# Pair products in spans of 128 rows, one second factor for five tiles, and g moved into the weights

**Profiler page.** One profiled execution on the slowest core, in us unless ns is written; L12 is line 12 of the kernel. 1 busy time (PEld: TensorE's weight loads), 2 busy tenths in 40 slices (PEclk: granted clock), 3 DMA queues, 4 the chain that ended last, 5 costly groups with the idle time before them and its releaser, 6 DMA issues. The chain is left out here.

```text
span 1094.5 us, 12919 instructions
## 1 busy us (share of the span) xinstructions
PE 937.1 (86%) x3730; PEld 683.2 (62%) x3730; DVE 825.0 (75%) x3258; ACT 190.8 (17%) x719; POOL 288.1 (26%) x312
## 2 busy tenths in 40 slices
PE   0575889999999999999999999999999998885212
PEld 0254547677677777777777777677777676653212
DVE  4860998987977444439999954598899688889874
ACT  2533250414514000000000000000000000006543
POOL 7777727556630000000000000000000002224874
PEclk9788899999999999999999999999999999998555
DMA  8645987989855436998999995799999999998993
GB/s 254 223 116 159 311 306 271 313 307 313 316 188 164 143 126 190 413 414 296 404 408 412 417 378 172 244 363 391 356 376 408 399 390 408 407 404 330 426 427 160
DMA packets 102757, 342.07 MB, mean 313 GB/s; under 512 B 10787, under 2 KB 65325, under 8 KB 92446
## 3 DMA queue, kind: packets, MB, share of 16 engines
q1 hardware_dynamic: 88974, 308.45, 73.7%
q0 software_dynamic: 9600, 30.73, 9.3%
q10 hardware_dynamic: 4112, 2.06, 0.7%
HBM read 338.22 MB, written 2.98 MB: 312 GB/s over the span
## 5 line engine op out<-in xcount | busy, mean ns | idle before, releaser
L969 PE MATMUL acc<-raw,cross 125*128 125x300 f32 x2872 | 754.9, 420 | 35.2 <-DVE cross L642 30.2
L969 PEld LDWEIGHTS acc<-raw,cross 125*128 125x128 f32 x2872 | 539.3, 190 | 237.0 <-DVE cross L642 40.5
L642 DVE SCALAR_TENSOR_TENSOR cross<-first,g,second 125x128 f32<-125x128 f32 (+1 forms) x946 | 364.6, 424 | 151.8 <-PE acc L969 112.7
L536 POOL DMA_INDIRECT stream<-in_pair,idx x200 | 203.8, 1019 | 106.9 <-issue 58.2
L551 POOL TENSOR_TENSOR stream<-stream,o 128x300 f32<-128x300 f32 x63 | 50.2, 828 | 661.0 <-DMA stream<-in_lab 654.6
L691 DVE CUSTOM_DVE_ANT_0 stream<-stream,xp 128x300 f32<-128x300 f32 x497 | 196.1, 460 | 8.8 <-DMA stream<-in_lab 8.5
L585 DVE SCALAR_TENSOR_TENSOR junk<-stream,wsc 128x300 f32<-128x300 f32 x400 | 169.2, 465 | 16.4 <-DMA stream<-in_pair,idx 16.4
L928 PE MATMUL xp<-stream,early 128*128 128x301 f32 x400 | 111.7, 429 | 10.1 <-DVE early L617 10.1
L928 PEld LDWEIGHTS xp<-stream,early 128*128 128x128 f32 x400 | 77.8, 195 | 39.1 <-DVE early L617 12.5
L723 ACT ACTIVATE xp<-stream 128x300 f32<-128x300 f32 x200 | 84.8, 424 | 53.3 <-DMA stream<-in_pair,idx 38.2
L812 ACT ACTIVATE f7s<-acc 128x300 f32<-128x300 f32 x4 | 1.7, 421 | 435.3 <-PE acc L969 435.3
(11 more groups left out here) (81 smaller groups left out, 276.1 us busy)
## 6 DMA issues: line engine op xcount, KB each, us to landing
raw<-in_w SPq DMA_DIRECT2D x158, 900.0 KB, 7.4
stream<-in_lab SPq DMA_DIRECT2D x56, 1500.0 KB, 10.9
second<-h_rows SPq DMA_DIRECT2D x82, 256.0 KB, 9.4
early<-in_lab SPq DMA_DIRECT2D x9, 1500.0 KB, 11.7
spare<-in_lab SPq DMA_DIRECT2D x9, 1500.0 KB, 12.1
second<-h_rows SPq DMA_DIRECT2D x76, 128.0 KB, 6.2
raw<-in_lab SPq DMA_DIRECT2D x4, 1500.0 KB, 25.8
stream<-in_pair,idx POOLq DMA_INDIRECT x200, 5.0
```

The costliest lines, as they stand in the source:

```text
L536: pool.indirect_dma_start(stream[:, slot(j, n), 0:E], None, a[f"pair_{n}"], bass.IndirectOffsetOnAxis(idx[:, j * FP + n:j * FP + n + 1], 0))\
L642: dve.scalar_tensor_tensor(chunks(cross[0:TP, x % CR, 0:(hi - lo) * P]), first[0:TP, lo:hi, k, :], g[0:TP, TR * r + k:TR * r + k + 1], chu ...
L969: ins = pe.matmul(acc[:, t, 0:E], cross[0:TP, x % CR, (t - lo) * P:(t - lo + 1) * P], raw[0:TP, v % RAWS, n * E:(n + 1) * E], start=False, ...
```

**Old kernel.**

| quantity | value |
|---|---|
| time, median of 3 runs | 1098.95 us (1097.67 to 1100.88) |
| the profiled execution: time, span | 1096.29 us, 1094.5 us |
| PE busy | 937.1 us (86%) |
| DVE busy | 825.0 us (75%) |
| ACT busy | 190.8 us (17%) |
| POOL busy | 288.1 us (26%) |
| HBM read | 338.22 MB; all moved at 313 GB/s mean |
| pair matmuls (L969) | 112.2 to 992.8 us |
| loads of `w7` (`raw<-in_w`) | 158 of 900 KB |
| loads of `second` | 82 of 256 KB, 76 of 128 KB |
| label loads | 80 of 1500 KB |

**Task.**

```python
q1 = _attn_pool(x, mask, w1, b1, w2)
q2 = _attn_pool(x, mask, w3, b3, w4)
h = jnp.concatenate([q1, q2], axis=1) @ w5 + b5
f6 = h @ w6 + b6
iu, ju = jnp.triu_indices(E, k=1)                 # E = 300
g = (v @ v.T)[iu, ju]
cross = h[:, iu] * h[:, ju] * g
f7 = cross @ w7 + b7                              # w7: 44850 x 300
out8 = jnp.concatenate([f6, f7], axis=1) @ w8 + b8
z = jnp.einsum('bu,bku->bk', out8, label_embedding)   # 512 x 200 x 300 labels
...                                               # top: 216 -> 512 -> 256 -> 1
```

**Modification.** Pair tiles have 128 pairs instead of 125. A unit (window) is five tiles that share one second factor; 69 windows and two last units, put together from shorter runs, make 355 tiles for a batch tile instead of 359. A load of `w7` is now five tiles (750 KB) in five buffers; there are 194 visits instead of 158. `second` holds one row block for each window and is loaded for two windows at once (three buffers). The copies of `h` repeated five times in `h_rows` are gone. VectorE makes all five tiles by one multiply of `first` with the broadcast second factor; `g` is no longer in it. ScalarE multiplies the loaded `w7` tiles by `g` in place, two visits ahead, and TensorE waits for that. Where a visit serves one batch tile and the attention still runs, ScalarE scales three tiles of five and VectorE takes `g` with the other two. ScalarE's attention steps are now placed between these by a dictionary, as the others' are. The label chunks stand 13 and then 20 tiles apart, instead of 14 and 22.

```diff
-DG, TP = 5, 125
+DG = 5
-JOIN, ALONE = 34, 38
+JOIN, ALONE = 44, 48
-RAWS = 4
-CR = 8
+RAWS = 5
+CR = 5
+SR = 3
+def scaled(v):
+    u, lo, hi = VISITS[v]
+    return 3 if u < WN and hi - lo == 1 and ENDS[v] <= BUSY else tiles_of(u)
...
-            size = 9 if j < 2 * AHEAD else 11 if x < TH * JOIN - 8 else 6
+            size = 9 if j < 2 * AHEAD else 13
...
-        x = later(x, 14 if c < 2 * LC else 22) if c % LC else max(later(DONE[t], 18), later(x, 14))
+        x = later(x, 13 if c < 2 * LC else 20) if c % LC else max(later(DONE[t], 18), later(x, 14))
...
             def cross_tile(x):
-                dve.scalar_tensor_tensor(chunks(cross[0:TP, x % CR, 0:(hi - lo) * P]), first[0:TP, lo:hi, k, :],
-                                         g[0:TP, TR * r + k:TR * r + k + 1],
-                                         chunks(second[0:TP, v % RAWS, again, 0:(hi - lo) * P]), ALU.mult, ALU.mult)\
-                    .then_inc(s_cr, 1)
+                    other, n = second[:, f % SR, sub, (t - lo) * P:(t - lo + 1) * P], scaled(v)
+                    ins = dve.tensor_tensor(cross[:, x % CR, 0:n, :], first[:, t, DG * s:DG * s + n, :],
+                                            other.unsqueeze(1).broadcast_to([P, n, P]), ALU.mult)
+                    for k in range(n, DG):
+                        ins = dve.scalar_tensor_tensor(cross[:, x % CR, k, :], first[:, t, DG * s + k, :],
+                                                       g[:, DG * u + k:DG * u + k + 1], other, ALU.mult, ALU.mult)
+                    ins.then_inc(s_cr, 1)
...
+            def scale(v):
+                u = VISITS[v][0]
+                act.wait_ge(s_raw[v % RAWS], 16 * (v // RAWS + 1))
+                for k in range(scaled(v)):
+                    tile = raw[0:rows_of(u, k), v % RAWS, k * E:(k + 1) * E]
+                    act.activation(tile, tile, ACT.Copy, scale=g[0:rows_of(u, k), DG * u + k:DG * u + k + 1])\
+                        .then_inc(s_sc, 1)
...
             for x in range(len(TILES)):
+                v, t = TILES[x]
+                if t == VISITS[v][1] and v + LEAD < len(VISITS):      # LEAD = 2
+                    scale(v + LEAD)
+                for step, j, b in SCALAR.get(x, ()):
...
             def multiply(x):
-                if n == 0:
-                    pe.wait_ge(s_raw[v % RAWS], 16 * (v // RAWS + 1))
                 pe.wait_ge(s_cr, x + 1)
-                for t in range(lo, hi):
-                    ins = pe.matmul(acc[:, t, 0:E], cross[0:TP, x % CR, (t - lo) * P:(t - lo + 1) * P],
-                                    raw[0:TP, v % RAWS, n * E:(n + 1) * E], start=False, stop=x == DONE[t],
+                for k in range(tiles_of(u)):
+                    if t == lo and k < scaled(v):
+                        pe.wait_ge(s_sc, SCALED[v] + k + 1)
+                    rows = rows_of(u, k)
+                    ins = pe.matmul(acc[:, t, 0:E], cross[0:rows, x % CR, k, :], raw[0:rows, v % RAWS, k * E:(k + 1) * E],
```

More of the change, by code:

```diff
@@ L43 @@
-TH = TR // 2
-RAWS = 4
-CR = 8
[L46 to L59, removed]
+LEFT, PERIOD = 2 * P, 45
@@ new lines, with tiles_of @@
+WINDOWS = [(s, DG * (r + 1) + P * s) for r in range(ROUNDS) for s in range(2)]
+WINDOWS += [(2, LEFT + DG * (m + 1)) for m in range(PERIOD // DG)]
+KINDS = 3
+RUN, RIM, ARC = 25, 10, 12
+EDGE = LEFT + P - 2 * PERIOD
+LAST = [[(0, 140), (0, 145), (0, 150), (1, 91), (1, 103)], [(0, 140), (0, 145), (0, 150), (1, 115), (1, 127)]]
+LAST_ROW = [LEFT, LEFT + RUN]
+WN = len(WINDOWS)
+UNITS_OF_W7 = WN + len(LAST)
+HD = 464
+assert LEFT + 2 * RUN - 1 + E // 2 < HD and ROUNDS * DG * 2 == E
+def tiles_of(u):
+    return DG if u < WN else len(LAST[u - WN])
@@ new lines, in rows_of, with alone @@
+def rows_of(u, k):
+    return P if u < WN else (RUN * DG, RIM * ARC)[LAST[u - WN][k][0]]
+JOIN, ALONE = 44, 48
+def alone(t):
+    return [(WN + n, t, t + 1) for n in range(len(LAST))]
+VISITS = ([(u, 0, 1) for u in range(JOIN)] + [(u, 0, 2) for u in range(JOIN, WN)] + alone(0)
+          + [(u, 1, 3) for u in range(JOIN)] + alone(1)
+          + [(u, 2, 3) for u in range(JOIN, ALONE)] + [(u, 2, 4) for u in range(ALONE, WN)] + alone(2)
+          + [(u, 3, 4) for u in range(ALONE)] + alone(3))
@@ new lines @@
+RAWS = 5
+CR = 5
+SR = 3
+TILES = [(v, t) for v, (_, lo, hi) in enumerate(VISITS) for t in range(lo, hi)]
+ENDS = np.cumsum([hi - lo for _, lo, hi in VISITS]).tolist()
+BEGUN = np.concatenate([[0], np.cumsum([tiles_of(VISITS[v][0]) for v, _ in TILES])])
+DONE = [max(x for x, (_, n) in enumerate(TILES) if n == t) for t in range(BT)]
+FILLS, FILL_OF = [], {}
+for v, visit in enumerate(VISITS):
+    u = visit[0]
+    if u % 2 and u < WN and VISITS[v - 1] == (u - 1,) + visit[1:]:
+        FILLS[-1].append(v)
+    else:
+        FILLS.append([v])
+    FILL_OF[v] = (len(FILLS) - 1, len(FILLS[-1]) - 1)
@@ L62, in later, with fill_parts, fill_count, place @@
+def fill_parts(f):
+    return 1 if VISITS[FILLS[f][0]][0] < WN else 2
+def fill_count(f):
+    return 16 * sum(fill_parts(n) for n in range(f % SR, f + 1, SR))
 def later(x, n):
     return int(np.searchsorted(BEGUN, BEGUN[min(x, len(TILES))] + n))
+def place(m):
+    return int(np.searchsorted(BEGUN, m, "right")) - 1
 GB = 64
@@ L85 @@
 ORDER = BIG + tuple(f for f in range(F) if f not in BIG)
[L88 to L96, removed]
-def pair_order():
[L101 to L108, removed]
+def pair_order():
+    p = np.arange(P)
+    row = np.zeros((2, UNITS_OF_W7, DG, P), int)
+    for u in range(UNITS_OF_W7):
+        for k in range(tiles_of(u)):
+            if u < WN:
+                s, begin = WINDOWS[u]
+                row[0, u, k] = k + (P * s + p if s < 2 else LEFT + p % PERIOD)
+                row[1, u, k] = begin + p
+            else:
+                kind, step = LAST[u - WN][k]
+                if kind == 0:
+                    n = LAST_ROW[u - WN] + p // DG
+                    row[0, u, k], row[1, u, k] = n + p % DG, n + step
+                else:
+                    n = EDGE + p // ARC
+                    row[0, u, k], row[1, u, k] = n, n + step + p % ARC
+    i, j = row % E
+    there, seen = np.zeros(i.shape, bool), np.zeros((E, E), bool)
+    for u in range(UNITS_OF_W7):
+        for k in range(tiles_of(u)):
+            for n in range(rows_of(u, k)):
+                lo, hi = sorted((i[u, k, n], j[u, k, n]))
+                there[u, k, n] = lo < hi and not seen[lo, hi]
+                seen[lo, hi] = True
+    assert there.sum() == PAIRS
+    return i, j, there
 def label_slot(c):
@@ L149, in divided @@
         vector(x, "rden", j, 0)
+        scalar(x, "q", j, 0)
         tensor(later(x, 8), "transpose", j, 0)
+        scalar(later(x, 8), "qT", j, 0)
         if j % 2:
             tensor(later(x, 16), "h", j // 2, 0)
[L154 removed]
+            scalar(later(x, 16), "h", j // 2, 0)
+    m = 0
     for j in range(AHEAD, GROUPS):
         for b in range(NB):
[L157 removed]
+            size = 9 if j < 2 * AHEAD else 13
             for n in range(GN):
[L159 to L160 removed]
+                vector(place(m + n * size // GN), "score", j, b * GN + n)
+            half, m = m + size // 2, m + size
+            end = place(m - 1)
+            scalar(end, "abs", j, b)
+            if b == NB - 1:
+                scalar(end, "exp", j, 0)
             if j == AHEAD:
@@ L163, in place_attention @@
             if b == 0:
-                vector(x - 1, "max", j - 1, 0)
+                maximum(end, j - 1)
             if b == 1:
-                weighed(x - 1, j - 1, 0)
+                weighed(end, j - 1, 0)
             if b in (2, 3):
-                weighed(x - 2, j - 1, 2 * b - 3)
-                weighed(x - 1, j - 1, 2 * b - 2)
+                weighed(place(half), j - 1, 2 * b - 3)
+                weighed(end, j - 1, 2 * b - 2)
             if b == 4:
-                divided(x - 1, j - 1)
+                divided(end, j - 1)
     j = GROUPS - 1
-    vector(later(x, 4), "max", j, 0)
+    x = place(m)
+    maximum(later(x, 4), j)
     for b in range(NB):
@@ L179 @@
 place_attention()
+BUSY = max(SCALAR)
+def scaled(v):
+    u, lo, hi = VISITS[v]
+    return 3 if u < WN and hi - lo == 1 and ENDS[v] <= BUSY else tiles_of(u)
+SCALED = np.concatenate([[0], np.cumsum([scaled(v) for v in range(len(VISITS))])]).tolist()
 H_AT = {t: min(x for x, steps in TENSOR.items() if ("h", t, 0) in steps) for t in range(1, BT)}
@@ L268, in build @@
         ones = sb("ones", [1, P])
+        side = sb("side", [P, 1])
+        wsc = sb("wsc", [P, 2, E + 1])
+        room = sb("room", [P, 10 * P])
+        last = room[:, :].rearrange("p (k b) -> p k b", b=P)
+        junk = room[:, 0:2 * E].rearrange("p (n e) -> p n e", n=2)
+        sa, es, pr = (room[:, 2 * E + 4 * FP * n:2 * E + 4 * FP * (n + 1)].rearrange("p (a s n) -> p a s n", a=2, s=2)
+                      for n in range(3))
         ids = sb("ids", [P, GROUPS * FP], I32)
         idx = sb("idx", [P, GROUPS * FP], I32)
[L271 to L278, removed]
```

(113 more changed lines are left out.)

196 lines of the change are left out of this document (80 added, 116 removed).

**Effect.** Change in run time: +0.75%.

The changed kernel takes 1107.93 us (median of 4 runs, 1104.44 to 1108.23) where the kernel before takes 1098.41 us. The ratio is 1.0075, with a 95% interval of 1.0049 to 1.0101: it became slower, by some 8 us by this ratio (9.5 us between the two medians). The profiled execution of the changed kernel took 1104.44 us, its span is 1102.4 us; it is the fastest of its four runs, so differences of the two traces (7.9 us of span) show a little less than the timed ones.

A forecast was written before the change was run, and what follows sets the result against it. The prediction took TensorE as the pace from first to last pair tile, with DMA engines binding near the end of the pairs. It summed 1099 - 8 - 6 - 3 - 1 = 1081 us and said 1082, range 1070 to 1096.

The forecast's parts named there:

- 8 us come off this path whatever else happens: First to last pair tile, TensorE setting the pace: four tiles fewer for each of four batch tiles, 16 tiles, save 8 us.
- the 0 to 2 us that the forecast gave to VectorE's shorter work: Stretch before 200 us, beside the attention: VectorE's cheaper work on five tiles, not the pace there, gives only 0 to 2 us.
- 6 us of the idle time won: Near the end of the pairs, DMA engines full: fewer bytes a tile win 6 of TensorE's 11.6 us idle time.
- 3 us for one label chunk more: Before the tail of about 100 us: one label chunk more is done by then, saving 3 us.
- ScalarE fits, with little room: Single visits: ScalarE's five multiplies take 2.2 us, within the 2.5 us TensorE needs for the five tiles.
- the rival of 30 us: In-order ScalarE holds scaled weights back 0.3 us in each of some 100 single visits, ending at 1112 us; slower given 0.11.

**Why the prediction was wrong.**

The forecast was 1082 us with a range of 1070 to 1096, and 0.83 for faster. Measured were 1107.93 us against 1098.41, a ratio of 1.0075 (1.0049 to 1.0101).

**The main cause: after the second batch tile's sum it is the loads that decide when the kernel ends, and all the saved TensorE work lies there; and at that sum the changed kernel arrives 9 us late.** In one profiled execution each, the time from the second batch tile's finished sum to the end of the span is 398.4 us in the kernel before (514 pair tiles follow) and 397.3 us in the changed one (490 follow). It stayed between 395.1 and 399.3 us in five variants of the changed kernel: with small loads spread out, with the label chunks 12.5 tiles apart on average, with both, with ScalarE's multiplies left out, and with ScalarE taking the finished sum first. It moved only when bytes were taken away: with 24 MB less of weights loaded after that sum, and everything else as it was, it was 372.3 us, TensorE's waits from the third sum on to the fourth fell from 19.0 to 0.5 us, and the kernel took 1083.01 us (ratio 0.985, 0.9834 to 0.9867). TensorE does not wait for loads in all of that time. From the second to the third sum it is busy for 134.0 of 137.5 us, and the DMA engines move 349 GB/s; from the third to the fourth they move 395 GB/s, and TensorE idles.

**"8 us come off this path whatever else happens."** The forecast took TensorE for the pace from the first pair tile to the last and put down four tiles fewer for each batch tile as time won. This is the step that failed first. The number is right (16 tiles of 0.505 us), the place is wrong. The new visit list puts 930 pair tiles before the second sum, where there were 922, and 490 behind it, where there were 514. So TensorE got 4 us more work before that sum and 12 us less behind it. There the tiles moved too: 46 fewer lie between the second and the third sum (240 for 286), which came 137.5 us apart instead of 158.5, and 22 more between the third and the fourth (250 for 228), together with 14 label chunks instead of 10, where the DMA engines are full; these came 154.2 us apart instead of 139.1. With the tail 4.7 us longer, some 1 us was left of it all. A table of tiles and chunks between the handovers, made from the visit lists of both kernels, would have shown where the work goes.

**The 9 us before the second sum.** They add up from the trace: the first pair matmul starts 5.7 us sooner (106.6 instead of 112.2 us), for which the prediction had no term; eight more tiles cost 4.0 us; and 10.7 us are lost in between (598.6 us from the first pair to the second sum against 583.9, less the 4.0). Of the first, some 3 us belong to the change: the wait of TensorE right before that matmul is 10.5 to 11.5 us in the seven profiles with the new layout and 13.9 us before. The rest may be chance, since the first pair starts from 106.6 to 111.3 us in them. That the wait is shorter because the repeated copies of `h` are no longer written and read is likely and was not tested.

What is lost in between shows as two kinds of waits. TensorE's waits for VectorE's products beside the attention, up to 205 us and without the one before the first pair, are 9.5 us in all, where they were 4.2: the 0 to 2 us that the forecast gave to VectorE's shorter work do not show. And a stall of 1.42 + 10.88 us stands at the handover from the first batch tile to the second, where the kernel before had no wait of this kind. There the queue of SyncE issues no weights for 13.3 us (435.3 to 448.7 us): the new last units need ten small loads, whose issue alone takes 7.9 us. The prediction has no term for these small loads, neither for their issue nor for their moment. The changed kernel also has less room there: by the two schedules, 60 pair tiles lie between the last attention step and the first batch tile's sum (420 to 480), where there were 132 (382 to 514), and the first of the eight label loads of 1500 KB fall into it.

Spreading the ten loads did not help: TensorE then waited 13.5 us for VectorE, which waited for the last of them, behind label loads, and the kernel took 1110.76 us. With ScalarE taking the finished sum before it scales the next weights, the wait at the handover was 4.6 us instead of 10.9, and the stretch from the first pair to the second sum took 593.9 us instead of 598.6; without ScalarE's multiplies it took 593.4 us. So some 5 of the 10.7 us go with ScalarE, which holds the finished sum back behind late weights. This rests on single profiles, though two others that leave this part alone (another label distance, fewer weight bytes behind it) took 598.9 and 599.9 us: the kernel with the sum taken first took 1104.48 us (1.0046, 1.0029 to 1.0063), not clearly less than the changed one. The rest is not separated; it is likely that the time to bring in weights, last factors and labels together is scarce there.

**"6 us of the idle time won."** The forecast counted 163 KB a tile instead of 171 and some 5 MB less after the second sum. But weights are loaded by the visit, and more visits now serve one batch tile alone. Behind the second sum 64 loads of 900 KB became 77 of 750 KB, 57,600 KB against 57,750: no byte of weights is saved, and in the whole kernel they grew by 3,300 KB. What fell is the second factor. All in all 148.07 MB moved after the second sum before and 144.41 MB now, 3.7 MB less, and this did not turn into time. The waits of TensorE from the taking of the third sum to the fourth rose from 13.7 us (9.2 for VectorE behind the second factor, 4.0 for weights, 0.5) to 19.0 us. The second factor is no longer what ends last; the weights are, with loads of 10 to 14 us in the chain. One contribution is plain in the windows from 750 to 850 us: the DMA engines move 339 and 347 GB/s there, where they moved 382 and 392 GB/s before, which leaves 4.4 MB, 11 us at 407 GB/s, for later. Partly this is the distance of the label chunks, the next point, and partly that fewer tiles, to which the chunks are keyed, lie in that stretch.

**"3 us for one label chunk more."** The forecast had one chunk more done before the tail. It is one chunk fewer, 49 instead of 50. The distance of 13 tiles is rounded up to whole steps, and a step is now five tiles: it comes out as 15, where 14 used to be 14. The tail is 105.5 us instead of 100.8. With 51 chunks before the end of the pairs it was 98.6 us, 3.5 us for each chunk; but the pairs then ended 5.9 us later and the kernel took 1105.27 us (1.0072, 1.0050 to 1.0094). Here too what one part of the last 400 us gains, another gives back.

**"ScalarE fits, with little room" and the rival of 30 us.** The forecast held that ScalarE scales five tiles of weights in less time than TensorE needs for them; the rival was that ScalarE, working in order, holds the weights back by 30 us in all. Both were half right. Five multiplies take 2.28 us in a row, as forecast (2.2), and the late waits for scaled weights are waits for the load, plus about 0.55 us of ScalarE. With the multiplies left out the kernel took 1100.84 us (1.0027, 1.0013 to 1.0041), 7 us less than with them, not 30; TensorE's late waits were 18.2 us, now on the loads directly. The rival named the right kind of mechanism (ScalarE in order, behind a wait) and the wrong size, and what was held back was the finished sum, at the handover, behind the weights of later visits.

**What stays open.** The 398 us are longer than their bytes. With 24 MB (58 us at 410 GB/s) taken away the gain was 25 us, since TensorE's own work then became the limit up to the last sum (busy for 265.5 of the 266.6 us before it) and the tail stayed at 105.7 us. How the rest is shared between the label buffers, which can't be filled ahead, and the order of loads on the one queue was not separated. Nor was it tried to leave the visit list and the number of tiles before the second sum as they were, so the part of the new list in the loss is argued from the counts. The five variants with nearly the same time after the second sum all have the same tiles and bytes there; only the run with fewer bytes shows what binds. That time rests on single profiles; the spans of the changed kernel's four runs go from 1102.4 to 1106.4 us.

**What to carry to other kernels.**

Before a gain is summed, split the work at the handovers and ask for each part which resource ends last there; a saving counts in the parts where its engine sets the pace, and even there it is lost again when a later part waits for loads that were not brought in meanwhile. A new visit list can move work between the parts, and it changes how often each load is used. Count new small loads by the time of their issue and by what is queued behind them, not by their bytes, and look at what else must land in the same 30 us. Where a schedule is kept in steps, compute the distances again when the step grows: 13 became 15 here, and a label chunk was lost.

**What the runs showed of the hardware.**

- The issue of a small patterned load is dear on its queue: 7.86 us for ten loads of 60 and 62.5 KB, 0.79 us each, against 0.33 us for a load of 750 KB of weights in the same kernel. Issued while the DMA engines were full, the next ten took 19.39 us, and a single load of weights just before them 4.58 us. The Trainium skill, page DMA: Bandwidth & Descriptors, section Issuing engines are not separate DMA queues, says that the time to initiate a DMA is usually small relative to the DMA itself; in the first row it is not, as 62.5 KB are 0.16 us of transfer at 410 GB/s.
- ScalarE's copy of 128x300 with its scale read from a column of `g` takes 532 ns, where the same shape without such an operand took 441 ns, the figure behind the forecast. The Trainium skill, page ScalarE: Activation LUTs, section What ACT_TABLE_LOAD costs, gives 186 ns + 0.833 ns an element and about 93 ns for each such operand, 529 ns for 300 elements by its formula; the trace agrees. Five in a row took 2.28 us, 0.46 us each, less than 5 x 0.532, so they overlap.
- The DMA engines moved 404 to 418 GB/s in the full windows of 50 us and 427 GB/s in the tail of the kernel before. The Trainium skill, page DMA: Bandwidth & Descriptors, section Specifications, gives 435 GB/s as the ceiling of the fabric; the rows lie below it.
- After the stall of 10.9 us the granted clock was lower. The windows of the changed kernel around it, with the clock in the third column from the end (the engine is idle in the first of them, and the ten matmul records at 471.71 us took 4.05 us, where the same ten at the next handover, 705.48 us, without a stall, took 2.69):

```profile
460.00:471.00 11.00, 0.16 (x1) 0.00 (x0) 0.00 (x0) 4.87 (x11) 0.00 (x0) 0.69 1.02 420
471.00:476.00 5.00, 4.96 (x14) 3.54 (x15) 0.00 (x0) 2.72 (x6) 0.00 (x0) 0.65 1.02 425
476.00:481.00 5.00, 5.00 (x20) 3.54 (x19) 1.24 (x3) 0.06 (x1) 0.00 (x0) 1.00 0.83 280
```

  The mean of 0.65 mixes the levels of 1.2 and 2.4 GHz. This stall so cost TensorE 1.4 us more in these matmuls than its own length.
